# A fused four-stage transformer kernel: two tokens per step of the recurrence, the spectral norms by one scan, and a new order of the work

## The chip, the cores and the metric

The kernel runs on the eight cores of one Trainium2 chip. Each core takes one of eight sequences of 512 tokens by 128 features, and the cores exchange nothing. The metric is the device time in microseconds (us) of the slowest core. Before the change it is 99.76 us, the median of three runs.

## The reference, cut to what matters

```python
x = layernorm(x + attention(x))       # 16 heads of 8, causal softmax, low-rank keys and values, W_O
x = layernorm(x + gelu(x@U1@V1 + b1) @ U2 @ V2 + b2)          # rank 32, hidden 512
x = layernorm(x + recurrence(x))      # below
x = layernorm(x + (silu(x@Wg.T) * (x@Wu.T)) @ Wd.T)           # integer weights / 127, hidden 384

def spectral_normalize(W):            # for W_A, W_B, W_C (128 x 128)
    u = ones / sqrt(128)
    for _ in range(10):
        v = W.T @ u; v = v / (norm(v) + 1e-12)
        u = W @ v;   u = u / (norm(u) + 1e-12)
    v = W.T @ u; v = v / (norm(v) + 1e-12)
    return W / (u @ (W @ v))
def recurrence(x):                    # A, B, C spectrally normalised
    h = h @ A.T + x_t @ B.T           # for t = 0 .. 511
    return hs @ C.T
```

## The kernel before

The 512 tokens are four tiles of 128. All compute instructions are written out by hand, one list per engine; each engine works through its list in order, and semaphores join the lists. What stands late in a list waits for all that stands ahead of it. The order of the work is set by these five lists alone (TensorE: the calls from `s1(0)` on at the end of the block; GpSimd, ScalarE and VectorE: the calls at the end of their blocks; SyncE: the DMAs).

**Start (0 to 11 us).** TensorE makes `keep_warm` matmuls on zeros (`WARM_START`, L814) until the first weights are in, folds low-rank weights (L828), multiplies `xT` by the weights (L832, L833), and picks heads out of queries and keys in three bf16 parts (`select`, L822), with more `keep_warm` matmuls between (`WARM_HIGH`, `WARM_MID`).

**Attention (11 to 58 us).** Four quads of four heads. For each quad, ten tiles of scores (`s1`, with the causal mask added by `mask1`, L979 and L980) are reduced to row maxima by VectorE (`reduce`, 40 of them); the maxima are split in two bf16 parts (`hi`, `lo`), transposed on TensorE (`max_t`) and put into the query operand, either by copies (`DIRECT` pairs, `copy_max`) or by a copy and two DMAs (`BOUNCED` pairs, `bounce`). Ten tiles of transposed scores (`s2`) then go through ScalarE's exponential (`exp`, L575), GpSimd's mask (`mask`, L485) and the matmuls with the values (`pv`, L1022). The values themselves (`values`, L886) are made between the first `s1` tiles. Four warm-up matmuls stand ahead of score tiles 12, 14, 16 and 18 (`WARM_TILES`).

Between these runs the spectral normalisation: `spectral(1)` to `(5)` make powers of the matrices on vectors, `spectral(6)` (L931) gathers 21 squared norms for each of the three matrices on three partitions, GpSimd takes their roots in three instructions (`roots`, L457) and then makes 21 dependent steps, one instruction each (`scale`, L468), and three more (`sigma`); `spectral(7)` (L934) spreads the result, and ScalarE scales the matrices (`scale_w`, L564).

**After attention (58 us on).** All matmuls are float32, 128 by 128, each recorded as two. The transposed contexts go back (`last_ctx_t`, `ctx_back`), then each stage does for each tile: the residual into the PSUM bank by a matmul with the identity (`residual`, L1092, L1094, L1096), the branch on top (`branch`), VectorE's statistics (`moments` L749, `aggr`), GpSimd's inverse root (`root`, L494), VectorE's normalisation (`norm`, L758), a transpose (`transpose`, L1131) and its copy (`copy_t`; `copy_b` adds the bias `b2` once more for the residual of stage 1).

The recurrence is a scan by doubling over the 512 tokens: after `input(i)` (B x for tile i), `level(k, q)` multiplies the states of tile q shifted back by 2^k tokens by A^(2^k) (L1196), and VectorE's `add(k, q)` (L776) adds. The tiles need 7, 8, 9 and 9 levels (`LEVELS`), 33 in all. `power(k)` squares the matrix and its transpose (L1142, L1147), eight times. The last stage has, for each tile, three matmuls each of `gate` (L1206), `up` (L1213) and `branch(3, i)` (L1113), ScalarE's silu and VectorE's `product`.

## Time and profile before

| | |
|---|---|
| median of 3 runs | 99.76 us (99.56 to 99.91) |
| profiled execution, its time | 99.67 us |
| its slowest core, first to last instruction | 98.1 us |
| spans of the eight cores | 97.3 to 98.1 us |
| busy: TensorE / VectorE / ScalarE / GpSimd | 91.1 / 66.9 / 52.6 / 44.8 us |
| last matmul of the last branch ends | 94.5 us |

The time of an execution contains the span and about 1.6 us around it. "Busy" of TensorE is the time in which at least one matmul is under way. In a timeline, PEld is TensorE's weight load and PE its matmul; a 128 by 128 float32 matmul is two records of each.

### The profile page before, as it was taken

To read this page: it belongs to the slowest core of one execution; us is meant where nothing else is said; L and a number is where in the kernel's file an instruction comes from. 1 tells how busy PE (TensorE), PEld (TensorE's weight loads), DVE (VectorE), ACT (ScalarE), POOL (GpSimd) and SP (SyncE) were. 2 spreads that over 40 slices of the span, in tenths; PEclk is the share of its full clock that TensorE was granted. 3 is DMA by queue.
4 is the path that set the end of the run, shared out by engine and by line. 5 is a ranking of instruction groups with operands and counts; after the bars stand their busy time and mean duration, and the time that the engine had idled before them with its cause. 6 is when DMAs were issued, how large, how long until landed. Compare 5 with 4: busy or idle time off the path is not lost.

```text
span 98.1 us, 2414 instructions; the slowest of 8 cores (97.3 to 98.1 us)
## 1 busy us (share of the span) xinstructions
PE 91.1 (93%) x806; PEld 61.0 (62%) x807; DVE 66.9 (68%) x201; ACT 52.6 (54%) x124; POOL 44.8 (46%) x106
## 2 busy tenths in 40 slices
PE   4999899999999999999989799999999999999950
PEld 1343346466768244435245258888789999999940
DVE  3878789998739849999313224994437799766661
ACT  3147763482548737968969488137866710323300
POOL 6504991012986809998897700440242002232240
PEclk9999999999999669999999999999999999999998
DMA  2451665162000000000210000000000000000001
GB/s 9 144 173 47 116 95 75 12 168 79 2 3 8 0 2 4 1 8 0 57 33 0 0 0 0 7 0 0 0 0 0 7 3 0 0 0 7 27 27 53
DMA packets 2787, 2.86 MB, mean 29 GB/s; under 512 B 856, under 2 KB 2232, under 8 KB 2776
## 3 DMA queue, kind: packets, MB, share of 16 engines
q1 hardware_dynamic: 2344, 2.06, 9.5%
q0 software_dynamic: 288, 0.40, 2.1%
q10 hardware_dynamic: 144, 0.26, 0.7%
q8 instruction: 7, 0.11, 0.5%
q14 instruction: 4, 0.03, 0.1%
HBM read 1.64 MB, written 0.26 MB: 19 GB/s over the span
## 4 chain that ended last, share of the span: by engine, by line
PE 65%; POOL 17%; issue 5%; DVE 5%; DMA 3%; ACT 2%; POOLq 1%; ACTq 0%
POOL scales L468 7%; PE bank_s L1196 6%; POOL probs L485 4%; PE bank_s L1157 4%; PE bank_ctx L1022 3%; PE bank_misc L900 3%; POOL nrm L457 3%; DMA w<-w_in 3%; PE bank_s L1206 3%; PE bank_s L822 3%; PE bank_s L958 2%; PE bank_misc L1196 2%; PE bank_misc L1142 2%; PE bank_s L1113 2%; PE bank_s L1096 2%
## 5 line engine op out<-in xcount | busy, mean ns | idle before, releaser
L575 ACT ACTIVATE probs<-bank_s 128x512 f32<-128x512 f32 x40 | 21.7, 597 | 6.8 <-PE bank_s L1000 2.9
L494 POOL TENSOR_TENSOR rstd<-mv,minus_half 128x1 f32<-128x1 f32 x16 | 8.7, 550 | 30.6 <-DVE mv L755 30.5
L690 DVE TENSOR_REDUCE row_max<-bank_s 128x4 f32<-128x512 f32 x16 | 10.6, 686 | 2.4 <-PE bank_s L980 2.4
L1022 PE MATMUL bank_ctx<-probs,v_aug 128*9 128x512 f32 (+3 forms) x128 | 11.8, 462 | 0.3 <-POOL probs L485 0.3
L688 DVE TENSOR_REDUCE row_max<-bank_s 128x1 f32<-128x512 f32 x16 | 10.3, 683 | 1.3 <-PE bank_s L980 1.3
L485 POOL TENSOR_SCALAR_AFFINE_SELECT probs<-probs 128x512 f32<-128x512 f32 x12 | 7.4, 630 | 1.3 <-ACT probs L575 1.3
L979 PE MATMUL bank_s<-causal_x,ident_x 64*128 64x256 bf16 (+1 forms) x40 | 8.0, 259 | 0.0
L758 DVE TENSOR_SCALAR xn<-bank_s,mv,rstd 128x128 f32<-128x128 f32 x16 | 6.4, 403 | 1.9 <-POOL rstd L494 1.9
L749 DVE BATCH_NORM_STATS2 stats<-bank_s 128x6 f32<-128x128 f32 x16 | 4.7, 296 | 4.2 <-PE bank_s L1106 3.4
L468 POOL TENSOR_SCALAR scales<-scales,eps_scaled,nrm 3x1 f32<-3x1 f32 x20 | 6.6, 332 | 1.6
L776 DVE TENSOR_TENSOR h_sb<-bank_s,h_sb 128x128 f32<-128x128 f32 x24 | 6.3, 290 | 0.9 <-PE bank_s L1196 0.7
L606 ACT ACTIVATE hid<-bank_s,b 128x128 f32<-128x128 f32 x16 | 4.5, 376 | 4.6 <-PE bank_s L1157 4.6
L1196 PE MATMUL bank_s<-h_sb,pw 128*128 128x128 f32 x42 | 6.9, 277 | 0.0
L980 PE MATMUL bank_s<-causal_x,ident_x 64*128 64x128 bf16 (+1 forms) x40 | 6.6, 209 | 0.0
L692 DVE TENSOR_REDUCE row_max<-bank_s 128x2 f32<-128x512 f32 x8 | 5.3, 685 | 1.7 <-PE bank_s L980 1.7
...
L822 PE MATMUL bank_s<-parts,sel 128*128 128x512 bf16 x20 | 5.5, 378 | 0.4 <-DVE parts L661 0.2
L1196 PEld LDWEIGHTS bank_s<-h_sb,pw 128*128 128x128 f32 x42 | 5.7, 191 | 0.0
L958 PE MATMUL bank_s<-qk 50*128 50x512 bf16 x16 | 5.5, 411 | 0.3 <-DVE qk L668 0.3
L457 POOL TENSOR_TENSOR nrm<-nsq,halves 3x7 f32<-3x7 f32 x3 | 4.4, 1488 | 2.3 <-ACT nsq L513 2.3
L997 PE MATMUL bank_s<-qk 50*128 50x512 bf16 x16 | 4.9, 380 | 0.0
L960 PE MATMUL bank_s<-qk 50*128 50x384 bf16 x16 | 4.8, 328 | 0.1
...
## 6 DMA issues: line engine op xcount, KB each, us to landing
...
qk<-max_rows SPq DMA_DIRECT2D x12, 2.0 KB
...
```

What stands on the lines that cost most here:

```text
L457: nc.gpsimd.tensor_tensor(nrm[:, cols], nsq[:, cols], halves[:, cols], ALU.pow)._wait_ge(s_spr, 6).then_inc(s_po, 1)
L468: nc.gpsimd.tensor_scalar(scales[:, k:k + 1], before, eps_scaled[:, :], nrm[:, k:k + 1], ALU.mult, ALU.add)._wait_ge(s_po, k + 3).then_inc ...
L485: nc.gpsimd.affine_select(out=blk, in_=blk, compare_op=ALU.is_ge, fill=0.0, base=0, pattern=[[0, HPQ], [1, P]], channel_multiplier=-1)._wa ...
L494: nc.gpsimd.tensor_tensor(rstd[:, stage, i:i + 1], mv[:, stage, i, 1:2], minus_half[:, :], ALU.pow)._wait_ge(s_aggr[stage], i + 1).then_in ...
L575: nc.scalar.activation(prob_tile(n, kind, pp, u), bank_s2[:, k % 3, :], ACT.Exp, scale=SCALE)._wait_ge(s_s2, k + 1).then_inc(s_exp, 1)
L688: best = v.tensor_reduce(row_max[:, n, FIRST_MAX + 3, pp, u:u + 1], scores, AX_X, ALU.max)
L690: best = v.tensor_reduce(row_max[:, n, 0:THIRDS + 1, pp, u], scores.rearrange("p (t c) -> p t c", c=P), AX_X, ALU.max)
L822: return mm(bank, sel[0:SELECTED_ROWS, w, part, p, :], parts[0:SELECTED_ROWS, PARTS * w + part, :], start=(part == 0), stop=(part == PARTS ...
L958: mm(dst, operand(0, n, pp, u, 3 * P, SEQ), operand(1, n, pp, u, 0, SEQ), start=True, stop=False)
L979: mm(blocks, picked(u, 0), causal_x[rows, HALF * u:HALF * u + P].unsqueeze(1).to_broadcast([HALF, nb, P]), start=False, stop=False)
L1022: last = mm(bank_ctx[32 * h:32 * h + HD + 1, j * P:SEQ], v_aug[:, j, HPQ * n + h, :], prob_block(n, j, h), start=(j == 0), stop=(j == KEY_ ...
L1196: mm(STATE[q][:, 0:P], mT, state(at, q, d), start=True, stop=True)._wait_ge(s_state[q], k + 1).then_inc(s_level[q], 1)
```

## The change

- **Pairs of steps.** Tiles 2g and 2g+1 hold the even and the odd tokens of half g of the sequence (`tokens`, a stride of two where `xT` and `ctxT` are read). The recurrence runs over the odd tokens alone with A squared, in two groups of 128 instead of four tiles: `input(g)` is two matmuls, `level(k, g)` uses `pw[k]`, the groups have 7 and 8 levels. The even tokens' outputs are made by `direct(i)` with CB plus the identity and `branch(2, i)` with CA, shifted by one state. `products` makes AB, CB and CA during attention, from a fifth scaled matrix.
- **Norms by one scan.** `spectral(6)` puts all 63 squared norms on 63 partitions, one GpSimd instruction takes the roots, `pick_roots` and a new `spectral(7)` put them back on three partitions, and one VectorE scan (`norms`) replaces the 21 `scale` steps. `spectral(8)` spreads the result; the five `scale_w` move from ScalarE to GpSimd. The selecting matrices are made by two VectorE reductions at the start.
- **Small spectral results** of `spectral(1)` to `(5)` stand in the last quarter of the context bank, no longer in the misc bank.
- **Last quad.** Pair (3, 0) becomes `DIRECT`; VectorE copies its maxima.
- **Residuals** of stage 1 are added by VectorE (`add_residual`) from `xn` plus bias, and the bias is added by GpSimd (`bias`) with `b2` as a full 128 by 128 tensor; the four residual matmuls of that stage go. Stages 0, 2 and 3 keep theirs (in stage 2 two of them are inside `direct`).
- **New orders** on TensorE, GpSimd, ScalarE and VectorE. The matmuls for the values take the places of `WARM_HIGH` and `WARM_MID`; `WARM_TILES` is empty; `WARM_START` is 6. Four of the nine `dequant` instructions of GpSimd move behind attention.
- Semaphores are one per tile where they were counts.

```diff
+RESIDUAL_ON_PE = tuple((a, b) for a in (2, 3) for b in range(BLK))
...
-LEVELS = (7, 8, 9, 9)
-POWERS = max(LEVELS) - 1
+LEVELS = (7, 8)
+POWERS = max(LEVELS)
...
-DIRECT = ((0, 0), (3, 1))
+DIRECT = ((0, 0), (3, 0), (3, 1))
...
-WARM_START, WARM_FOLD, WARM_HIGH, WARM_MID = 5, 1, 2, 1
-WARM_TILES = (12, 14, 16, 18)
+WARM_START, WARM_FOLD = 6, 1
+WARM_TILES = ()
...
+        def tokens(x, i):
+            first = i // 2 * 2 * P + i % 2
+            return x[:, first:first + 2 * P - 1:2]
...
+            def roots():
+                nc.gpsimd.tensor_tensor(nrm[:, :], nsq[:, :], halves[0:3 * NORMS, :], ALU.pow)._wait_ge(s_spr, 6).then_inc(s_po, 1)
...
+            def pick_roots():
+                pool.wait_ge(s_picks, 2)
+                nc.gpsimd.tensor_scalar(picked_nrm[:, :], pick[:, :], nrm[:, 0:1], None, ALU.mult)._wait_ge(s_po, 1).then_inc(s_po, 1)
...
-            def scale(k):
-                if k == 0:
-                    pool.wait_ge(s_gain, 2)
-                before = ones[0:3, 0:1] if k == 0 else scales[:, k - 1:k]
-                nc.gpsimd.tensor_scalar(scales[:, k:k + 1], before, eps_scaled[:, :], nrm[:, k:k + 1],
-                                        ALU.mult, ALU.add)._wait_ge(s_po, k + 3).then_inc(s_po, 1)
...
+            def scale_w(to):
+                src, m = ((0, 0), (3, 0), (4, 1), (5, 2), (1, 1))[to]
+                nc.gpsimd.tensor_scalar(wn[:, to, :], wabc[:, src, :], rsig[:, m:m + 1], None, ALU.mult)._wait_ge(s_spr, 8).then_inc(s_wn, 1)
...
+            def bias(i):
...
+                nc.gpsimd.tensor_tensor(x_b[:, i, :], xn[:, 0, i, :], b2[:, :], ALU.add)._wait_ge(s_norm[0][i], RESULT).then_inc(s_xb, 1)
...
+                                        ALU.pow)._wait_ge(s_norm[stage][i], VARIANCE).then_inc(s_norm[stage][i], 1)
+            hi(0, 0); lo(0, 0); hi(0, 1); lo(0, 1); dequant(5); gains(); hi(1, 0); lo(1, 0); odd_products();
+            even_products(); mask(0, 0); hi(1, 1); lo(1, 1); roots(); pick_roots(); mask(0, 1); mask(0, 3);
+            mask(0, 2); hi(2, 0); lo(2, 0); sigma(0); sigma(1); dequant(1); sigma(2); mask(1, 0); dequant(6);
+            lo(2, 1); scale_w(0); mask(1, 1); scale_w(1); mask(1, 3); scale_w(2); mask(1, 2); dequant(2);
+            scale_w(3); scale_w(4); mask(2, 0); dequant(8); mask(2, 1); mask(2, 3); hi(3, 1); mask(2, 2);
+            root(0, 0); root(0, 1); dequant(3); bias(0); root(0, 2); bias(1); dequant(4); root(0, 3); bias(2);
+            bias(3); root(1, 0); dequant(0); root(1, 1); root(1, 2); root(1, 3); root(2, 0); root(2, 1);
+            dequant(7); root(2, 2); root(2, 3); root(3, 0); root(3, 1); root(3, 2); root(3, 3)
...
+            exp(35); exp(36); exp(37); exp(38); exp(39); copy_power(0); gelu_table(); copy_ctx_back(1);
+            copy_power(1); copy_t(0, 0); copy_power(2); gelu(0); gelu(1); copy_low(0); gelu(2); copy_low(1);
+            copy_power(3); gelu(3); copy_low(2); copy_power(4); copy_low(3); copy_t(1, 1); copy_input(0);
+            copy_power(5); copy_t(1, 2); silu_table(); copy_input(1); copy_power(7); silu(0); silu(1);
+            silu(2); silu(3)
...
+            v.tensor_reduce(pick[:, :], ident[0:3 * NORMS, 0:3 * NORMS].rearrange("p (m k) -> p m k", m=3), AX_X, ALU.add).then_inc(s_picks, 1)
+            v.tensor_reduce(same_power[:, :], ident[0:3 * NORMS, 0:3 * NORMS].rearrange("p (m k) -> p k m", m=3), AX_X, ALU.add).then_inc(s_picks, 1)
...
+            def norms():
+                dve.wait_ge(s_gain, 2)
+                v.tensor_tensor_scan(scales[:, :], eps_scaled[:, 0:1].to_broadcast([3, NORMS]), misc[0:3, 0:NORMS], 1.0,
+                                     ALU.mult, ALU.add)._wait_ge(s_spf, 7).then_inc(s_spr, 1)
...
+                src = BRANCH[stage][i][:, 0:P] if in_bank(stage, i) else z[:, stage - 1, i, :]
+                v.tensor_scalar(xn[:, stage, i, :], src, mv[:, stage, i, 0:1], rstd[:, stage, i:i + 1],
+                                ALU.subtract, ALU.mult)._wait_ge(s_norm[stage][i], DEVIATION).then_inc(s_norm[stage][i], 1)
...
+            def add_residual(stage, i):
...
+                before = x_b[:, i, :] if stage == 1 else xn[:, stage - 1, i, :]
+                v.tensor_tensor(z[:, stage - 1, i, :], BRANCH[stage][i][:, 0:P], before, ALU.add)._wait_ge(s_y[stage], i + 1).then_inc(s_z[stage - 1], 1)
...
+                products = POWER[:, 0:3 * P].rearrange("p (i c) -> p i c", i=3)
+                dve.wait_ge(s_const, 2)
+                v.tensor_copy(products_sb[:, 0:3:2, :], products[:, 0:3:2, :])._wait_ge(s_prodd, 1).then_inc(s_prod, 1)
+                v.tensor_tensor(products_sb[:, 1, :], products[:, 1, :], ident[:, :], ALU.add).then_inc(s_prod, 1)
...
+            def add(k, g):
+                v.tensor_tensor(state(min(k + 1, LEVELS[0]), g), STATE[g][:, 0:P], state(k, g), ALU.add)._wait_ge(s_level[g], k + 1).then_inc(s_state[g], 1)
...
+            reduce(24); inverse_root(); reduce(25); reduce(26); norms(); reduce(27); reduce(28); reduce(29);
+            comb(2, 1); hi(2, 1); reduce(30); reduce(31); copy_ctx(0); reduce(32); reduce(33); reduce(34);
+            reduce(35); comb(3, 0); hi(3, 0); lo(3, 0); reduce(36); copy_max(3, 0, 0); copy_max(3, 0, 1);
+            reduce(37); copy_products(); reduce(38); reduce(39); ctx_recip(0); comb(3, 1); lo(3, 1);
+            ctx_norm(0); copy_max(3, 1, 1); ctx_recip(1); copy_ctx(2); ctx_norm(1); ctx_recip(2); ctx_norm(2);
+            copy_last_ctx(0); copy_last_ctx(1); last_ctx_recip(0); last_ctx_norm(0); last_ctx_recip(1);
+            copy_ctx_back(0); last_ctx_norm(1); moments(0, 0); aggr(0, 0); moments(0, 1); aggr(0, 1); norm(0, 0);
+            norm(0, 1); moments(0, 2); aggr(0, 2); moments(0, 3); copy_t(0, 1); aggr(0, 3); norm(0, 2);
+            copy_t(0, 2); norm(0, 3); copy_t(0, 3); add_residual(1, 0); moments(1, 0); aggr(1, 0);
+            add_residual(1, 1); moments(1, 1); aggr(1, 1); norm(1, 0); norm(1, 1); add_residual(1, 2);
+            copy_t(1, 0); moments(1, 2); aggr(1, 2); add_residual(1, 3); moments(1, 3); aggr(1, 3); norm(1, 2);
+            add(0, 0); norm(1, 3); add(1, 0); copy_t(1, 3); add(2, 0); copy_power(6); add(3, 0); add(0, 1);
+            add(4, 0); add(1, 1); add(5, 0); add(2, 1); add(6, 0); add(3, 1); moments(2, 0); aggr(2, 0); add(4, 1);
+            moments(2, 1); aggr(2, 1); add(5, 1); norm(2, 0); add(6, 1); copy_t(2, 0); add(7, 1); norm(2, 1);
+            moments(2, 2); copy_t(2, 1); moments(2, 3); aggr(2, 2); norm(2, 2); product(0); aggr(2, 3);
+            copy_t(2, 2); product(1); norm(2, 3); moments(3, 0); copy_t(2, 3); aggr(3, 0); product(2);
+            moments(3, 1); aggr(3, 1); product(3); norm(3, 0); moments(3, 2); aggr(3, 2); moments(3, 3);
+            aggr(3, 3); norm(3, 1); norm(3, 2); norm(3, 3)
...
-            keep_warm(bank_s1[:, 2, :], WARM_HIGH)
+            value(0); value(1)
...
-            keep_warm(bank_s1[:, 2, :], WARM_MID)
+            value(2); value(3).then_inc(s_qkv, 1)
...
-                        last = mm(misc[:, m * width:(m + 1) * width], matrix[:, m, :], us[:, m, first:first + width],
+                        last = mm(small_results[:, m * width:(m + 1) * width], matrix[:, m, :], us[:, m, first:first + width],
...
+                    mm(misc[0:3 * NORMS, 0:1], moments_sb[:, :, :].rearrange("p m k -> p (m k)"), ones[:, 0:1], start=True, stop=True).then_inc(s_spf, 1)
+                elif i == 7:
+                    mm(misc[0:3, 0:NORMS], picked_nrm[:, :], same_power[:, :], start=True, stop=True)._wait_ge(s_po, 2).then_inc(s_spf, 1)
...
+                        last = mm(dst, state(LEVELS[0], i // 2, 1), products_sb[:, 2, :], start=False, stop=True)
...
+                        last = mm(dst, state(LEVELS[0], i // 2), wn[:, 3, :], start=not in_bank(stage, i), stop=True)
+                    last._wait_ge(s_state[i // 2], LEVELS[i // 2] + 1)
...
+            def direct(i):
+                pe.wait_ge(s_prod, 2)
+                branch_bank(2, i)
+                mm(BRANCH[2][i][:, 0:P], x_t[:, 1, i, :], products_sb[:, 1, :], start=True, stop=False)._wait_ge(s_tc[1][i], 1)
...
+            def products():
+                use_misc("products", 0)
+                for to, (left, right) in enumerate(((4, 1), (4, 3), (0, 3))):
+                    last = mm(POWER[:, to * P:(to + 1) * P], wn[:, left, :], wn[:, right, :], start=True, stop=True)
...
+                if k < POWERS - 1:
+                    mm(POWER[:, 0:P], mT, m, start=True, stop=True)
...
+                mm(STATE[g][:, 0:P], products_sb[:, 0, :], x_t[:, 1, 2 * g, :], start=True, stop=False)._wait_ge(s_tc[1][2 * g], 1)
+                mm(STATE[g][:, 0:P], wn[:, 2, :], x_t[:, 1, 2 * g + 1, :], start=False, stop=True)._wait_ge(s_tc[1][2 * g + 1], 1).then_inc(s_in, 1)
...
-                mm(STATE[q][:, 0:P], mT, state(at, q, d), start=True, stop=True)._wait_ge(s_state[q], k + 1).then_inc(s_level[q], 1)
+                if g == 0 or k >= LEVELS[0]:
+                    pe.wait_ge(s_pw, k + 1)
+                if g == 1:
+                    pe.wait_ge(s_state[0], k + 1)
+                mm(STATE[g][:, 0:P], pw[:, k, 1, :], state(k, g, 1 << k), start=True, stop=True)._wait_ge(s_state[g], k + 1).then_inc(s_level[g], 1)
...
+            s1(0); mask1(0); s1(1); s1(2); mask1(1); select1(0, 2); mask1(2); s1(3); mask1(3); select1(1, 2);
+            s1(4); s1(5); mask1(4); mask1(5); s1(6); mask1(6); select1(0, 3); fold_w1(); s1(7); s1(8); s1(9);
...
+            s2(5); s1(20); s1(21); mask1(20); s2(6); spectral(6); mask1(21); s1(22); s2(7); mask1(22);
+            s2(8); s1(23); mask1(23); pv(0, 0); max_t(1, 1); s1(24); s2(9); s1(25); mask1(24); spectral(7);
+            mask1(25); s2(10); s1(26); s2(11); mask1(26); pv(0, 1); s2(12); s1(27); mask1(27); s1(28);
+            s2(13); s2(14); mask1(28); s1(29); mask1(29); max_t(2, 0); s1(30); s2(15); pv(0, 3); s1(31);
+            mask1(30); s2(16); s1(32); mask1(31); s2(17); s2(18); spectral(8); pv(0, 2); mask1(32); s1(33);
+            s1(34); s2(19); mask1(33); mask1(34); max_t(2, 1); pv(1, 0); s2(20); s2(21); s1(35); s1(36);
+            mask1(35); s2(22); pv(1, 1); pv(1, 3); s2(23); mask1(36); s1(37); s2(24); max_t(3, 0); s1(38);
+            mask1(37); s2(25); s2(26); pv(1, 2); s2(27); s2(28); products(); mask1(38); s2(29); s1(39);
+            s2(30); mask1(39); ctx_t(0); s2(31); s2(32); s2(33); pv(2, 0); max_t(3, 1); pv(2, 1); pv(2, 3);
+            s2(34); s2(35); s2(36); ctx_t(1); pv(2, 2); s2(37); s2(38); s2(39); pv(3, 0); pv(3, 1); ctx_t(2);
+            pv(3, 3); pv(3, 2); power(0); last_ctx_t(0); last_ctx_t(1); residual(0, 0); ctx_back(0);
+            residual(0, 2); residual(0, 1); branch(0, 0); ctx_back(1); branch(0, 1); power(1); residual(0, 3);
+            branch(0, 2); branch(0, 3); transpose(0, 0); power(2); transpose(0, 1); hidden(0); hidden(1);
+            transpose(0, 2); power(3); low(0); hidden(2); transpose(0, 3); branch(1, 0); low(1); hidden(3);
+            branch(1, 1); low(2); power(4); transpose(1, 0); branch(1, 2); low(3); transpose(1, 1); branch(1, 3);
+            input(0); power(5); level(0, 0); residual(2, 1); transpose(1, 2); level(1, 0); transpose(1, 3);
+            power(6); level(2, 0); input(1); level(3, 0); level(0, 1); level(4, 0); level(1, 1); level(5, 0);
+            level(2, 1); level(6, 0); direct(0); level(3, 1); branch(2, 0); branch(2, 1); level(4, 1); power(7);
+            level(5, 1); level(6, 1); transpose(2, 0); direct(2); level(7, 1); up(0); branch(2, 2);
+            residual(2, 3); transpose(2, 1); branch(2, 3); gate(0); up(1); gate(1); residual(3, 0);
+            transpose(2, 2); branch(3, 0); up(2); transpose(2, 3); residual(3, 2); residual(3, 1); gate(2);
+            branch(3, 1); gate(3); up(3); residual(3, 3); branch(3, 2); branch(3, 3)
```

## Rows read from the trace of the kernel before

**Rows 1.** The page, part 1: busy time of each engine.
```profile
PE 91.1 (93%) x806; PEld 61.0 (62%) x807; DVE 66.9 (68%) x201; ACT 52.6 (54%) x124; POOL 44.8 (46%) x106
```

**Rows 2.** Stretches, core 4: length, busy PE, PEld, DVE, ACT, POOL, granted clock, DMA.
```profile
11.90:45.90 34.00, 33.78 (x333) 18.73 (x332) 28.44 (x58) 21.04 (x47) 21.19 (x50) 0.95 0.17 35
36.70:58.20 21.50, 20.53 (x246) 9.30 (x242) 12.24 (x28) 17.13 (x37) 17.60 (x39) 1.00 0.05 12
74.00:94.50 20.50, 20.50 (x180) 20.16 (x178) 15.65 (x60) 6.60 (x18) 3.84 (x8) 1.00 0.03 8
```

**Rows 3.** The chain that ended last: start us, us, what.
```profile
5.09 0.43 PE bank_misc L814
...
16.30 1.09 PE bank_ctx L886 x8
...
21.60 0.32 PE bank_s L814
...
27.99 0.21 PE bank_s L814
...
32.87 1.71 PE bank_ctx L1022 x8
...
84.37 0.67 PE bank_s L1206 x6
```

**Rows 4.** The page, part 5: groups of instructions, busy us, mean ns.
```profile
L494 POOL TENSOR_TENSOR rstd<-mv,minus_half 128x1 f32<-128x1 f32 x16 | 8.7, 550 | 30.6 <-DVE mv L755 30.5
L690 DVE TENSOR_REDUCE row_max<-bank_s 128x4 f32<-128x512 f32 x16 | 10.6, 686 | 2.4 <-PE bank_s L980 2.4
...
L749 DVE BATCH_NORM_STATS2 stats<-bank_s 128x6 f32<-128x128 f32 x16 | 4.7, 296 | 4.2 <-PE bank_s L1106 3.4
L468 POOL TENSOR_SCALAR scales<-scales,eps_scaled,nrm 3x1 f32<-3x1 f32 x20 | 6.6, 332 | 1.6
```

**Rows 5.** Waits: who waited for whom, us in total, times, longest.
```profile
PE bank_misc L934 <- POOL dsig L480: 0.5, 1, 0.5
```

**Rows 6.** Groups by line and form, core 4: busy us, mean ns.
```profile
L931 PE MATMUL bank_misc<-moments_sb,pick 128*3 128x21 f32 x6 | 0.3, 195 | 0.0
```

**Rows 7.** Timeline, 58 to 65 us: start us, us, engine, line.
```profile
58.28 0.76 DVE L734 COPY ctx_sb<-bank_ctx 128x256 f32<-128x256 f32 x2 [3.27 <-PE bank_ctx L1022]
...
59.03 0.25 PEld L1061 LDWEIGHTS bank_s<-ident,ctx_sb 128*128 128x128 f32 x2
...
63.58 0.40 DVE L758 TENSOR_SCALAR xn<-bank_s,mv,rstd 128x128 f32<-128x128 f32 x1
...
64.03 0.14 PEld L1131 LDWEIGHTS bank_ctx<-ident,xn 128*128 128x128 f32 x1 [0.38 <-DVE xn L758]
...
64.22 1.86 PEld L1157 LDWEIGHTS bank_s<-x_t,w 128*128 128x128 f32 x16
```

**Rows 8.** Timeline, 73 to 85 us: levels and the adds behind them.
```profile
73.92 0.30 PEld L1196 LDWEIGHTS bank_s<-h_sb,wn 128*128 128x128 f32 x2
...
83.66 0.30 PEld L1196 LDWEIGHTS bank_misc<-h_sb,pw 128*128 128x128 f32 x2
83.66 0.48 PE L1196 MATMUL bank_misc<-h_sb,pw 128*128 128x128 f32 x2
...
84.18 0.29 DVE L776 TENSOR_TENSOR h_sb<-bank_misc,h_sb 128x128 f32<-128x128 f32 x1 [0.28 <-PE bank_misc L1196]
```

**Rows 9.** Timeline, 92 us to the end: the tail.
```profile
93.02 1.50 PE L1113 MATMUL bank_s<-wf,hid 128*128 128x128 f32 x12
...
95.75 0.41 DVE L758 TENSOR_SCALAR xn<-bank_s,mv,rstd 128x128 f32<-128x128 f32 x1 [0.26 <-POOL rstd L494]
```

**Rows 10.** Stretch 32 to 36 us of core 4, columns as in rows 2.
```profile
32.00:36.00 4.00, 4.00 (x33) 1.48 (x31) 2.46 (x5) 2.01 (x6) 1.98 (x5) 0.59 0.01 1
```

**Rows 11.** Spans and granted clocks of two cores.
```profile
core 1: 97.9 us, clock 0.994
...
core 3: 97.3 us, clock 1.000
```

402 lines of the change are left out of this document (174 added, 228 removed).

## The prediction

> **What bounds the kernel now.** I read the page first: TensorE is busy 93% of the span, the others at most 68% [rows 1]. Then the stretches: from 11.9 to 45.9 us TensorE is busy 33.8 of 34.0 us, from 74.0 to 94.5 us all of 20.5; VectorE has 5.6 us free in the first and 4.9 in the second [rows 2]. "Busy" alone could hide waiting, so I read the chain: three 128 by 128 float32 matmuls follow each other in 0.67 us, so one takes 0.222 [rows 3]. From the first `gate` (84.37 [rows 3]) to the last `branch` (ends at 94.5) the list holds 44 such matmuls and 3 transposes: 44 x 0.222 = 9.8 us, in 10.15 us; the rest, 0.12 each, is what a transpose costs. TensorE is the bound there, not only busy. Only at the end of attention does something else hold it: the 21 serial steps on GpSimd (0.33 us each [rows 4]), for which TensorE idles 0.5 us [rows 5].
>
> **The sum is made against the profiled execution, 99.67 us**; the median is 99.76, so 0.1 more.
>
> **Start.** A sixth warm-up matmul at 0.43 us [rows 3] stands ahead of the first fold. It costs 0.43 if the weights are there already, nothing if they are late; they come while the fifth has just ended. I take 0.2.
>
> **Attention.** Taken from TensorE: the values, 1.09 us, now in the places of three warm-up matmuls, where TensorE waited for ScalarE and VectorE anyway; four warm-up matmuls, two at 0.32 and two at 0.21, 1.06 us [rows 3]; the idle time before the spread, 0.5; two of the three matmuls of `spectral(6)`, 0.2 of the 0.3 us of that row [rows 6]. Added: `products`, 3 x 0.222 = 0.67; the new `spectral(7)`, between nothing and 0.22, taken at 0.22 as the nearest row of a small float32 matmul runs no shorter; three more transposes for pair (3, 0), between nothing and 0.2, left out against its two DMAs. Sum: -2.85 + 0.89 = -1.96. The cover: VectorE takes up about 2 us more (one 512-wide context copy at the 0.69 of a 512-wide reduction [rows 4], two maxima copies, products and scan), and has 5.6 free in that stretch; GpSimd gets five scalings for twenty steps. But TensorE also idled 1.0 us in 36.7 to 58.2, in handovers that tighter lists can widen; I give back 0.4. With the 0.2 of the start, **-1.4**, between 0 (VectorE's list sets the pace) and -3.
>
> The serial steps themselves (21 x 0.33, and gaps, some 9 us of GpSimd) I cost at only 0.5: masks and score tiles go on beside them. A scan's duration no row shows; between nothing and the 0.69 of a 512-wide reduction I take 0.3 for its 21 elements, and it hides among 40 reductions. What is queued behind it: VectorE's `reduce(27)`, if GpSimd's root of 63 numbers is late. Ahead of that root stand a mask, `hi` and `lo`; TensorE has about 3 us of other work between `spectral(6)` and `(7)`, the root path (copy, root 0.55, pick 0.33) needs 1.5.
>
> **From the last context to the MLP.** Today `last_ctx_t` loads at 59.03 behind four residual matmuls, though the copies that it needs began at 58.28 and last 0.76 for both halves; the first `hidden` loads at 64.22 [rows 7]. In the new list only `power(0)` (0.44) stands ahead, so the transposes start 0.3 earlier. VectorE then does no power copies between `moments` and `norm`, and GpSimd's first root (0.55 [rows 4]) starts after one tile's statistics, not two; but VectorE now makes one context copy itself. Step by step, from 58.21, the end of `pv`: `power(0)` to 58.65; transposes from 58.75, the first half normalised at 59.75, turned back and copied by VectorE (0.4) at 60.65; branch to 61.2; statistics and aggregate to 61.8; two roots to 62.95; `norm(0, 1)` (0.40 [rows 7]) to 63.4; transposed, and `hidden(0)` at 63.65: -0.55. From there to the first level, 9.7 us of full TensorE: four residual matmuls go (0.89), one second input matmul comes (0.22), -0.67. Against it, each tile has one more VectorE step, an add of 0.29 [rows 8], and the first group waits for tile 1 too: +0.22. **-1.0 at the first level.** GpSimd's four late dequants and four bias adds stand between the roots. I take each at a root's 0.55, nothing if they fall into its idle 30.6 us [rows 4]; the last root of stage 0 then comes 1.2 us later, but the matmul that needs it stands behind twelve of `hidden` (2.7 us) and those of `low` and `power`.
>
> **The recurrence.** 33 levels, 4 inputs, 4 branches, 4 residuals, 45 matmuls, become 15, 4, 4 and 4 (two direct, two residual), 27: 18 x 0.222 = 4.0 us less, and one of the powers' 16 matmuls goes. But now it is a chain. A level that had waited began its weight load at 83.66, and its add began at 84.18, 0.52 later [rows 8]; the add takes 0.29, and a load follows its releaser by 0.05 (a norm from 63.58 to 63.98, the load at 64.03 [rows 7]): **one round is 0.87 us** with rounding, in which the two groups give TensorE only 0.44 of work. The second group starts when tile 3 is normalised and transposed: `branch(1, 3)` ends 0.9 before the first level; add, statistics, root and norm take 0.29 + 0.3 + 0.55 + 0.4 [rows 4, 7, 8], the aggregate, the transpose and its copy are taken at 0.3 each, in all 2.4; VectorE's queue adds some 0.4, the input (0.44) and its copy 0.7. That puts `level(0, 1)` 3.0 us behind `level(0, 0)`. Seven rounds bring `level(7, 1)` to 3.0 + 6.1 = 9.1; `transpose(2, 0)` and `direct(2)` stand ahead of it and wait for `norm(2, 0)`, 0.2; its matmul 0.22: 9.5 us. Behind it stand 43 matmuls and 3 transposes, 9.95 us, and about 0.4 of waits (VectorE's list puts products and copies ahead of `norm(2, 2)` and `norm(2, 3)`). From first level to last branch: 19.85 us for 94.52 - 73.92 = 20.6 [rows 8, 9]. **-0.75.** Of 4 us taken off TensorE, 3.3 come back as waits.
>
> Here the Trainium skill would have it otherwise ("TensorE: Matmul & The Clock Gate", section "Step-by-step: what each phase is for"): TensorE may pull a weight load ahead of matmuls under way. The row does not show it: load and matmul of the waiting level begin together. By that rule a round would be a load of 0.11 shorter and the time 0.8 us less, an estimate.
>
> **Tail.** Today the last norm starts 1.2 us behind the last branch, when its root is done [rows 9]; behind it comes only its DMA. Now `norm(3, 1)` and `norm(3, 2)`, 0.40 each, stand behind the last statistics, and the last norm waits 0.15 for them.
>
> **Sum:** 99.67 - 1.4 - 1.0 - 0.75 + 0.15 = 96.67. One term is left open: five of the eight cores, the slowest among them, run 32 to 36 us at a granted 0.59, which is 1.2 GHz for most of it [rows 10], though TensorE was busy ahead of it. Of the cores without it one has a span 0.8 us below the slowest and one 0.2 [rows 11]. Less work and another order can move or remove it: between 0 and -0.8; I take -0.2. **96.5 us.**
>
> **Rivals.**
> *TensorE stays the bound.* If the handovers cost nothing, the 23 matmuls behind attention (5.1 us) and 1.8 net before it all count: 99.67 - 6.9 = 92.8. For it: rows 2. Against: the round of 0.87. Below my range from 94.2 down; chance 0.10.
> *Attention gives nothing.* VectorE's extra 2 us, and the scores' round from `s1` over the reduction (0.69) to the bank, pace it. 99.67 - 1.6 = 98.1. For: VectorE is busy 28.4 of 34 us. Against: it idles 5.6. Chance 0.14; inside my range.
> *The clock falls and stays: slower.* Today TensorE is never idle in 74 to 94.5 and the granted clock is 1.00. The change puts some 3.5 us of gaps into the levels and takes the four warm-up matmuls from attention. At the lower level a matmul takes twice 0.222. If the 43 matmuls behind the last level run so, they cost 9.6 more: 106.1. It decides from 14 slow matmuls on (3.2 / 0.222). For: the stretch at 0.59 shows that the clock can fall amid dense work, and `pv(0, 0)` took 1.71 us there [rows 3]. Against: each gap is about 0.4 us, with work between. Chance 0.06. The same page of the Trainium skill ("Part 1: The HAM clock gate") says that the throttled clock is the default and activity releases it, which speaks for this rival; rows 10 do not fit it, TensorE being busy before and in them.
> *The change doesn't do what it says*: the new norm path is late, spread and products stall TensorE by 3 us, and nothing is gained: 99.7, chance 0.03.
>
> **Chances and range.** Forecast 0.67 (95 to 98), and as above. My unknowns: attention 0 to -3, the clock dip 0 to -0.8, a round 0.8 to 0.95 (seven: -0.5 to +0.6; above by VectorE's queue). 94.2 to 98.8 leaves out the first rival, the slow one and a little, 2 in 10. Faster by over 0.3%, about what a measurement of this kernel can tell from no change: 0.90; within 0.3%: 0.03; slower: 0.07.
>
> **What would show it.** Right: L886's group at 7 to 9 us; `hidden(0)` at about 62; some 9.5 us from first to last level, TensorE busy about two thirds in it, two adds each 0.87 us; then 10.3 us dense to the last branch; granted clock 1.00 there. Attention ending near 56.8. Wrong: attention ending at 58 or later with VectorE full; TensorE waiting for GpSimd before the two new spectral matmuls; a level round above 1 us; a granted clock below 1 behind 70 us.

## The result, and the profile after

The changed kernel takes **100.3 us** (median of 7 runs, 100.0 to 101.88) where the kernel before takes 99.65 (7 runs, 99.45 to 99.91). The ratio is 1.0051, with a 95% interval of 1.0027 to 1.0075: **slower by 0.5%**, a small loss that the interval just separates from nothing. (A program on eight cores has a second, slower state in some of its executions; the ratio is taken over the four executions of seven outside it, 100.0 to 100.33, and so is below 100.3 / 99.65.) The forecast was 96.5. The profiled execution took 100.09 us with a longest span of 98.5, so 1.6 lie around the span, as before (99.67 and 98.1).

The page, of core 1, the slowest: busy time, and further down the granted clock in 40 slices of 2.46 us.

```profile
PE 91.3 (93%) x762; PEld 59.7 (61%) x762; DVE 66.0 (67%) x192; ACT 50.1 (51%) x113; POOL 39.5 (40%) x91
...
PEclk9999999999955559999999999999999999999999
```

TensorE has 44 matmul instructions less than in [rows 1] and yet is busy 0.2 us longer: some of its work got slower. Slices 12 to 15, 27 to 37 us, are at a granted 0.5. The spans and mean clocks of four of the eight cores:

```profile
core 1: 98.5 us, clock 0.948
core 2: 95.2 us, clock 0.974
...
core 4: 95.0 us, clock 0.974
...
core 6: 97.6 us, clock 0.941
```

Before, all cores lay between 97.3 and 98.1. Now the spans spread from 95.0 to 98.5, in two groups by the clock: six cores (mean 0.974 to 0.981) end at 95.0 to 96.5, two (0.941 and 0.948) at 97.6 and 98.5. Which cores are slow changes from run to run (cores 2 and 5 in the third, core 3 in the fourth, at 98.7 and 98.8). The metric is the slowest core, so one or two in eight are enough. Stretches of core 1, columns as in [rows 2], the granted clock third from the end:

```profile
24.00:28.00 4.00, 4.00 (x36) 3.10 (x36) 3.09 (x7) 2.27 (x7) 0.46 (x2) 0.87 0.01 1
28.00:32.00 4.00, 4.00 (x26) 2.67 (x28) 1.98 (x4) 2.12 (x5) 0.92 (x3) 0.50 0.02 5
32.00:36.00 4.00, 4.00 (x31) 1.51 (x27) 2.06 (x5) 1.84 (x6) 2.63 (x7) 0.50 0.01 5
36.00:40.00 4.00, 3.88 (x41) 1.87 (x44) 3.53 (x8) 2.90 (x6) 2.50 (x7) 0.85 0.01 1
```

and of core 4:

```profile
28.00:32.00 4.00, 3.91 (x32) 1.96 (x32) 3.49 (x7) 2.73 (x7) 2.57 (x8) 0.59 0.03 7
32.00:36.00 4.00, 3.92 (x48) 1.96 (x43) 3.01 (x7) 3.02 (x7) 2.76 (x8) 0.98 0.01 3
36.00:40.00 4.00, 4.00 (x54) 2.00 (x53) 3.82 (x9) 3.49 (x10) 3.35 (x8) 1.00 0.01 1
```

A granted 0.50 is 1.2 GHz, half of 2.4. Core 1 runs at it from 26.9 to 37.2 us, core 6 for as long; the other six for 3.4 us each. (Cores 2, 4 and 7 fall once more after 93.5 us, about 2 us behind their last matmul, where it costs nothing; such a fall at the very end is left out below.) Before, five cores had 3.4 us of it behind 31.8 us [rows 10] and three had none. TensorE is counted busy 3.88 to 4.00 of 4 us in all of core 1's stretches: the fall is in no row of idle time.

**Core 4 against core 4**, both with 3.4 us at the low level, is the comparison in which the clock cancels. Core 4 after, timeline: start us, us.

```profile
55.23 0.84 PE L1071 MATMUL bank_ctx<-probs,v_aug 128*9 128x128 f32 x16
...
61.51 1.86 PEld L1229 LDWEIGHTS bank_s<-x_t,w 128*128 128x128 f32 x16
...
71.44 0.30 PEld L1264 LDWEIGHTS bank_s<-h_sb,pw 128*128 128x128 f32 x2
...
72.32 0.30 PEld L1264 LDWEIGHTS bank_s<-h_sb,pw 128*128 128x128 f32 x2 [0.29 <-DVE h_sb L823]
...
80.61 0.49 PE L1264 MATMUL bank_s<-h_sb,pw 128*128 128x128 f32 x2
...
90.45 0.86 PE L1178 MATMUL bank_ctx<-wf,hid 128*128 128x128 f32 x6
...
92.54 0.41 DVE L790 TENSOR_SCALAR xn<-bank_ctx,mv,rstd 128x128 f32<-128x128 f32 x1
```

The last context matmuls end at 56.07, for 58.21. The first `hidden` loads at 61.51, for 64.22 [rows 7]. The first level stands at 71.44, for 73.92 [rows 8], the last at 80.61. The last branch ends at 91.31, for 94.52, and the last norm starts 1.23 later, for 1.23 [rows 9]. The span is 95.0, for 98.1: 3.1 us less, and the sum had 3.0. The levels stand 0.87 apart. The part that was counted came out nearly as counted in total, though not term by term; the cores with the long low stretch gave it back.

```profile
61.51:71.45 9.94, 9.63 (x95) 7.84 (x93) 5.63 (x24) 6.68 (x25) 5.34 (x11) 1.00 0.01 2
71.45:81.10 9.65, 9.05 (x56) 7.19 (x56) 6.38 (x24) 2.70 (x6) 2.15 (x4) 1.00 0.01 3
81.10:91.30 10.20, 10.20 (x90) 9.95 (x88) 6.57 (x22) 1.96 (x4) 2.25 (x5) 1.00 0.01 2
```

Here the three intervals behind attention are dense but for 0.3, 0.6 and 0 us, all at a clock of 1.00.

### The profile page after: what moved, and what is told of

Read it like the earlier page. It is cut to its first block, busy times and chain, and to the rows that moved or that the text cites. A ratio compares the mean times of both kernels' runs of the same rounds, so it can differ in the third digit from the quotient of the medians.

```text
span 98.5 us, 2310 instructions; the slowest of 8 cores (95.0 to 98.5 us)
## 1 busy us (share of the span) xinstructions
PE 91.3 (93%) x762; PEld 59.7 (61%) x762; DVE 66.0 (67%) x192; ACT 50.1 (51%) x113; POOL 39.5 (40%) x91
## 4 chain that ended last, share of the span: by engine, by line
PE 82%; DVE 8%; issue 3%; ACT 2%; POOL 1%; POOLq 1%
PE bank_ctx L1071 11%; PE bank_s L1264 6%; PE bank_s L1229 4%; PE bank_ctx L948 4%; PE bank_s L1026 3%; PE bank_s L1044 3%; PE bank_misc L859 3%; PE bank_s L867 3%; PE bank_s L1285 3%; PE bank_s L1046 3%; PE bank_s L1005 2%; PE bank_misc L1097 2%; PE bank_s L1007 2%; PE bank_s L1011 2%; PE bank_s L1027 2%
## 5 line engine op out<-in xcount | busy, mean ns | idle before, releaser
L711 DVE TENSOR_REDUCE row_max<-bank_s 128x1 f32<-128x512 f32 x16 | 10.8, 687 | 2.3 <-PE bank_s L1027 2.3
L1026 PE MATMUL bank_s<-causal_x,ident_x 64*128 64x256 bf16 (+1 forms) x40 | 10.4, 281 | 0.0
L1027 PE MATMUL bank_s<-causal_x,ident_x 64*128 64x128 bf16 (+1 forms) x40 | 8.4, 225 | 0.0
L1005 PE MATMUL bank_s<-qk 50*128 50x512 bf16 x16 | 6.4, 425 | 0.4 <-DVE qk L691 0.3
L537 ACT ACTIVATE pw<-bank_misc 128x256 f32<-128x256 f32 (+1 forms) x7 | 2.6, 373 | 7.6 <-PE bank_misc L1219 7.6
L823 DVE TENSOR_TENSOR h_sb<-bank_s,h_sb 128x128 f32<-128x128 f32 x15 | 4.4, 291 | 3.1 <-PE bank_s L1264 2.1
L1044 PE MATMUL bank_s<-qk 50*128 50x512 bf16 x16 | 5.9, 437 | 0.0
L1264 PEld LDWEIGHTS bank_s<-h_sb,pw 128*128 128x128 f32 x30 | 4.5, 188 | 2.4 <-DVE h_sb L823 1.2
L1007 PE MATMUL bank_s<-qk 50*128 50x384 bf16 x16 | 5.8, 371 | 0.0
L1046 PE MATMUL bank_s<-qk 50*128 50x384 bf16 x16 | 5.5, 349 | 0.0
L1026 PEld LDWEIGHTS bank_s<-causal_x,ident_x 64*128 64x128 bf16 x40 | 3.9, 102 | 2.2 <-issue 1.6
L790 DVE TENSOR_SCALAR xn<-bank_s,mv,rstd 128x128 f32<-128x128 f32 x11 | 4.3, 402 | 1.3 <-POOL rstd L521 1.1
```

The costliest lines, as they stand in the source:

```text
L711: best = v.tensor_reduce(row_max[:, n, FIRST_MAX + 3, pp, u:u + 1], scores, AX_X, ALU.max)
L1005: mm(dst, operand(0, n, pp, u, 3 * P, SEQ), operand(1, n, pp, u, 0, SEQ), start=True, stop=False)
L1026: mm(blocks, picked(u, 0), causal_x[rows, HALF * u:HALF * u + P].unsqueeze(1).to_broadcast([HALF, nb, P]), start=False, stop=False)
L1027: mm(blocks[:, :, HALF:P], picked(u, 1), causal_x[rows, HALF * u:HALF * (u + 1)].unsqueeze(1).to_broadcast([HALF, nb, HALF]), start=False, ...
L1044: last = mm(dst, operand(1, n, pp, u, 0, P), operand(0, n, pp, u, 0, SEQ), start=True, stop=not in_psum)
L1046: mm(dst[:, 0:3 * P], operand(1, n, pp, u, P, 2 * P), operand(0, n, pp, u, P, SEQ), start=True, stop=not in_psum)
```

## The experiments

**What the clock depends on.** The granted clock of each core in each run was read in stretches of 1 us; "low" below is the time at 1.2 GHz. The first run asks whether the warm-up matmuls do it.

```diff
-WARM_TILES = ()
+WARM_TILES = (12, 14, 16, 18)
```

> The changed kernel with the four warm-up matmuls of attention put back (score tiles 12, 14, 16, 18), nothing else. Theory A (the warm-up matmuls taken away let TensorE's clock stay at 1.2 GHz for about 10 us in some cores of the changed kernel): no core has more than one low stretch of about 3.5 us, the slowest span falls from 98.5 to 95.0 to 96.5 plus up to 1.06 for the four matmuls, so a time of 97.5 to 98.5 for the changed kernel's 100.3, 1 to 2% faster than the kernel before. Rival B (the new order of the work, whatever is warmed, makes the long low stretch): two cores or so of each execution still show a mean clock of 0.94 to 0.95, and the time is 100.3 to 101.3. Rival C (the four matmuls cover idle time only): the same clock as B and 100.3.

Measured: 100.93 us, ratio 1.0102 (1.0027 to 1.0177). The 10.2 us stretch is gone, but seven of the eight cores now have 6.8 us and one 3.4; spans 98.6 to 99.3 and 96.9. Theory A misses: the longest low time of a core is shorter, but the eight cores together have 51 us of it where the changed kernel has 41, and nothing is won. Rival B has the time right (100.3 to 101.3) and the clock wrong: no core is at 0.94 to 0.95. The opposite edit in the kernel before:

```diff
-WARM_TILES = (12, 14, 16, 18)
+WARM_TILES = ()
```

> The kernel before with its four warm-up matmuls in attention taken away, nothing else of the change. Theory A: long low stretches appear in some cores (a mean clock near 0.95 for 0.98), and the slowest core pays about 3.5 us for up to 1.06 saved: 101 to 102.5. Rival B (the order of the work makes it): the clock stays at 0.978 to 1.000, and the time is 98.7 to 99.7.

Measured: 103.89 us (median of 6; five lie in 103.81 to 103.93, one took 144.64), 4.2% above the 99.74 measured beside it, and more than the 101 to 102.5 expected. Cores, and stretches of core 2:

```profile
core 2: 102.3 us, clock 0.933
...
core 6: 96.1 us, clock 1.000
```

```profile
24.00:28.00 4.00, 3.95 (x33) 3.21 (x31) 3.36 (x8) 2.04 (x5) 2.97 (x8) 0.91 0.03 10
28.00:32.00 4.00, 4.00 (x26) 2.50 (x24) 1.25 (x2) 1.59 (x4) 2.38 (x6) 0.50 0.00 1
32.00:36.00 4.00, 4.00 (x27) 3.35 (x28) 2.08 (x5) 1.73 (x6) 2.10 (x5) 0.50 0.02 5
36.00:40.00 4.00, 4.00 (x31) 1.47 (x26) 1.76 (x4) 1.63 (x5) 1.53 (x4) 0.50 0.01 1
```

Three cores are low for 13.7 us, two for 3.4 twice, one for 3.4 once, and two never; those two end at 96.1 and 97.1, where the profiled cores of the kernel before end at 97.3 to 98.1. **Taking the four matmuls away is thus enough to bring a loss**, without anything else of the change. In the cores where it never comes they were worth up to 1.2 us, about the 1.06 at which the rows priced them.

```diff
-WARM_TILES = ()
+WARM_TILES = tuple(range(12, 22))
```

> The changed kernel with a warm-up matmul ahead of each of the ten score tiles 12 to 21. Theory A, if more of the same does more: the low stretch is short or gone in every core, which saves 1.7 us more than e1 in the best case, against six more matmuls of 0.21 to 0.32 us (1.3 to 1.9): 96.5 to 99. Rival B: long low stretches stay, and the ten matmuls cost 2.1 to 3.2 on top of 100.3: 101 to 103.5.

Measured: 104.48 us, ratio 1.0456 (1.0397 to 1.0514). Seven cores never go low and end at 97.9 to 98.6; core 6 has 10.2 us and ends at 102.8. So ten do hold the clock in most cores, for some 3.4 us of path, and one core is enough to spoil it (in the other five executions two to four cores are at mean clocks of 0.947 to 0.965): as a cure this costs more than it saves. The expectation of 96.5 to 99 left such cores out.

```diff
-            value(0); value(1)
+            keep_warm(bank_s1[:, 2, :], WARM_HIGH)
...
-            value(2); value(3).then_inc(s_qkv, 1)
+            keep_warm(bank_s1[:, 2, :], WARM_MID)
...
-select1(0, 3); fold_w1();
+select1(0, 3); values(); fold_w1();
```

> The changed kernel with the four value matmuls back inside attention (1.09 us) and the three warm-up matmuls back in their place at 7 to 9 us. If the values moved to 7 to 9 us bring what the sum of the prediction says, TensorE gets 1.09 us more in attention: a core with a short low stretch goes from 95.0 to 96.1, the time to about 101.4 if the long stretch stays. Rival D (the taken values are what lets the clock stay low): no mean clock below 0.96, and a time of 97.5 to 99.

Measured: 100.71 us, ratio 1.0084 (1.0046 to 1.0121). Two cores without any low time end at 95.7 and 95.9; the others have 6.8 us, five of them 3.4 at 20 to 24 us and 3.4 at 33 to 38. Rival D's time (97.5 to 99) misses too: no core has 10.2 us of low time any more, but six have 6.8, and together the eight have as much as in the changed kernel (41 us).

**Narrow matmuls.** What is TensorE doing ahead of the fall? Timeline of core 1 of the changed kernel, some matmuls of the spectral steps 2, 4 and 5:

```profile
21.75 0.91 PE L964 MATMUL bank_ctx<-m 128*128 128x128 f32 x6
...
26.14 0.83 PE L948 MATMUL bank_ctx<-us,m 128*128 128x4 f32 x6
...
27.77 1.44 PE L948 MATMUL bank_ctx<-us,m 128*128 128x4 f32 x6
```

Steps 2 to 5 take 128 by 128 float32 weights, and 1, 2 or 4 columns of data: six passes in 0.80 to 0.83 us, where six with 128 columns take 0.91 (the first row, of step 2). They start at 20.1 to 21.6 us for 23.3 to 25.3 before, and in seven cores the fall comes 0.8 to 2.6 us behind the end of step 5; in core 1 it comes between 4 and 5, at 26.9, and step 5 lasts 1.44. Before, the five cores that fall do so 0.6 to 0.8 us behind step 5. So the columns were repeated, without more instructions (the end of the call is cut; `small`, which reads the results, takes the first repeat):

```diff
-    last = mm(small_results[:, m * width:(m + 1) * width], matrix[:, m, :], us[:, m, first:first + width],
+    last = mm(small_results[:, m * 40:(m + 1) * 40], matrix[:, m, :],
+              us[:, m, first:first + width].unsqueeze(1).to_broadcast([P, 40 // width, width]),
```

> The changed kernel, with the twelve narrow matmuls of the spectral steps 2 to 5 (1, 2 or 4 columns against a 128 by 128 float32 weight) made 40 columns wide by repeating their columns; the repeats are not read. The changed kernel has these steps packed into 20.3 to 27.5 us, right ahead of the fall of the clock at 27 to 31 us; the kernel before has them at 24.0 to 32.0, right ahead of its fall at 32.2. Theory E (TensorE counts as little used in steps whose matmuls mostly load weights, and the packing of these steps lets the clock fall and stay low): fewer or shorter low stretches than the changed kernel, at next to no added TensorE time (a group of six passes took 0.83 with 1 to 4 columns and 0.91 with 128): slowest span 93.5 to 97, time 95.5 to 98.5. Rival (only real extra matmuls, or another place of them, matter): spans 95.0 to 98.5 and the time 100.3 as in the changed kernel.

Measured: 99.25 us, ratio 0.9933 (0.9897 to 0.9969). Cores 3 and 4 never go low and end at 94.6 and 95.2, three cores have 3.4 us (95.6 to 95.8), three 10.2 (97.3 to 97.7). That is 1 us less than the changed kernel's 100.3, and still outside the 95.5 to 98.5 expected. Within one execution, then, 3.4 us at the low level cost 0.8 us, and 10.2 cost 2.7.

Then steps 4 and 5 wider still, over the whole bank:

```diff
-    last = mm(small_results[:, m * 40:(m + 1) * 40], matrix[:, m, :],
+    bank, n = (bank_ctx[:, :], 160) if width == 4 else (small_results, 40)
+    last = mm(bank[:, m * n:(m + 1) * n], matrix[:, m, :],
```

> As the run with 40 columns, but the six matmuls of steps 4 and 5 are 160 columns wide, over the whole bank. Theory E: at least as few low stretches, the time 95.5 to 98; the width costs up to 0.1 us a group. If 40 columns do nothing and 160 do much, the width itself is what acts. Rival: 100.3.

Measured: **97.01 us**, ratio 0.9710 (0.9652 to 0.9768).

```profile
core 1: 94.3 us, clock 0.996
core 2: 95.5 us, clock 1.000
```

Core 2, stretches and a group of step 4:

```profile
28.00:32.00 4.00, 3.88 (x41) 2.48 (x43) 3.39 (x7) 2.90 (x9) 1.46 (x5) 1.00 0.02 5
32.00:36.00 4.00, 4.00 (x50) 1.86 (x42) 3.72 (x9) 3.10 (x8) 3.56 (x10) 1.00 0.02 6
```

```profile
26.55 1.09 PE L950 MATMUL bank_ctx<-us,m 128*128 128x160 f32 x6
```

No core goes low (the 0.996 is the end of the program, behind the last matmul), and in none of the four executions is a core's mean clock below 0.993; all spans of this one lie in 94.3 to 95.5. A group costs 1.09 us for 0.83, so 0.5 in all, and the time is 3.3 below the changed kernel's. The rival, 100.3, is out. With only steps 4 and 5 widened:

```diff
-                bank, n = (bank_ctx[:, :], 160) if width == 4 else (small_results, 40)
+                bank, n = (bank_ctx[:, :], 160) if width == 4 else (small_results, width)
```

> The changed kernel with the six matmuls of the spectral steps 4 and 5 made 160 columns wide, steps 2 and 3 narrow as the change has them. If the two steps right ahead of the fall are what decides, the clock is at 1.00 in all or nearly all cores, the spans are 94.3 to 95.5 and the time 96.8 to 97.3, as with all four steps widened (97.01). If all four count together, some cores have a low stretch and the time is 98 to 100.

Measured: **96.91 us**, ratio 0.9727 (0.9710 to 0.9744), no low time in any core, spans 94.1 to 95.4. The two steps are enough, and this is the lowest median measured, though not apart from the 97.01. Two things go with the columns in this edit: the two groups last 0.26 us longer each, and their results lie over the whole bank and not in its last quarter. They were not tried without the columns.

```diff
-WARM_TILES = ()
+WARM_TILES = (13, 15, 18, 19)
```

> The changed kernel with four warm-up matmuls as in the first experiment, but ahead of score tiles 13, 15, 18 and 19, that is right behind the spectral steps 2, 3, 4 and 5. Theory E: the place matters little, only the sum of wide and narrow work: two low stretches of 3.4 us as with the four at 12, 14, 16, 18, time 100.5 to 101.2. Rival F (a warm-up matmul right behind the steps keeps the clock up): one low stretch or none in every core, spans of 95 to 97, time 97 to 98.8. In both, if the four cost 1.9 us as they did at 12, 14, 16, 18 (a full-clock span of 95.2 against 93.3), they stand in the round of scores and reductions and not in idle time.

Measured: 101.06 us, ratio 1.0117 (1.0024 to 1.0211). Three cores have no low time (95.9 to 96.0), three 6.8 us (97.3 to 97.7), two 10.2 (99.3 and 99.4). Theory E has the time right (100.5 to 101.2) and the two low stretches in three cores of eight; rival F misses. The place right behind the steps is not better. The three spans without low time put four warm-up matmuls at 1.0 us, against 94.96 as the mean of the widened kernel: the 1.9 of the expectation came from taking 1.7 us off the changed kernel's 95.0 for its low time, which costs less than that.

**The same widening in the kernel before.**

```diff
-    last = mm(misc[:, m * width:(m + 1) * width], matrix[:, m, :], us[:, m, first:first + width],
+    n = 160 if width == 4 else 40
+    last = mm(misc[:, m * n:(m + 1) * n], matrix[:, m, :],
+              us[:, m, first:first + width].unsqueeze(1).to_broadcast([P, n // width, width]),
```

> The kernel before, its spectral matmuls of steps 2 and 3 made 40 and of steps 4 and 5 160 columns wide as in the run that gave 97.01 us; its four warm-up matmuls stay. If width is what keeps the clock up, the low stretch at 32 to 36 us is gone in all cores: spans of 97.3 to 97.9 as its cores without one have, so 98.9 to 99.6. Then the widened changed kernel is 1.9 to 2.6 us ahead of it at a granted clock of 1.00 on both sides. Rival (widening gives the change's kernel 2.7 us by something else than the clock): this one gains as much, 97 us.

Measured: 99.88 us, ratio 1.0019 (0.9983 to 1.0054). No core goes low, and it gains nothing: spans 96.9 to 98.4. This excludes that widening helps by something else than the clock. What it won from the 3.4 us of the kernel before may just have paid for matmuls that are 0.5 us longer; that would fit, and was not measured apart.

```diff
-WARM_TILES = (12, 14, 16, 18)
+WARM_TILES = ()
```

> The same, with the four warm-up matmuls of attention taken away too. Without the widening this took the kernel before from 99.74 to 103.89 us, with up to 13.7 us at the low clock. If the warm-up matmuls are there only to hold the clock and width can hold it in their place: no low stretch, spans 96.3 to 97.3 (up to 1.06 less), 97.9 to 98.9. If the width is not enough without them: low stretches in some cores and 100 to 104.

Measured: 99.99 us, ratio 0.9988 (0.9926 to 1.0050). Seven cores never go low in attention and end at 96.1 to 97.5; core 5 falls at 24.5, ahead of step 3, is low for 10.2 us and ends at 100.9. The six executions differ: three took 99.15 to 99.4, one 100.58, and two, each with one such core, 102.44 and 102.71. The width holds most of what the four matmuls held, not all.

**Terms of the sum**, on the widened kernel, where the clock is out of the way.

```diff
-RESIDUAL_ON_PE = tuple((a, b) for a in (2, 3) for b in range(BLK))
+RESIDUAL_ON_PE = tuple((a, b) for a in (1, 2, 3) for b in range(BLK))
...
-add_residual(1, 0); moments(1, 0);
+moments(1, 0);
...
-branch(1, 0);
+residual(1, 0); branch(1, 0);
```

(and so for tiles 1 to 3, and the four `bias` steps of GpSimd go)

> The widened changed kernel (97.01 us), with the first FFN's four residuals back on TensorE (an identity matmul of x and one of a row of ones with the bias row for each tile) in place of VectorE's four adds and GpSimd's four bias adds. By the prediction's sum the four identity matmuls are worth 0.89 and each add takes 0.22 to 0.29 of the path, so this is 0.7 slower with the ones-row matmuls coming on top (up to 0.9): 97.7 to 98.6. Rival (from the first hidden matmul to the first level the path runs over the GELUs, copies and roots and not over TensorE, which is why this interval did not get shorter in the changed kernel, 9.94 for 9.70 us): 96.8 to 97.4.

Measured: 100.24 us, 3.2 above the widened kernel (against before 1.0049, 1.0030 to 1.0069), and above the 97.7 to 98.6 expected. The rival falls: what TensorE gets more lengthens the way from `hidden` to the levels. Timeline of core 0, the identity matmul, the ones-row matmul and the branch:

```profile
64.94 0.39 PE L1151 MATMUL bank_s<-ident,x_t 128*128 128x128 f32 x2
65.25 0.48 PE L1155 MATMUL bank_s<-b,ones 1*128 1x128 f32 x2
65.67 0.49 PE L1167 MATMUL bank_s<-v,low_rank 128*128 128x128 f32 x2
```

From the ones-row matmul to the branch behind it pass 0.42 us, and 0.31 from the identity matmul to the ones-row one: 0.73 a tile, 2.9 for four. As the mean of eight cores, from the first `hidden` to the first level it takes 12.5 us for 9.9, nearly all of that. I had priced the ones-row at 0.22 at most; it is twice that. The other 0.8 came behind the first level (20.4 for 19.6 to the last branch); which wait it is was not followed.

> The widened changed kernel with the four value matmuls back in attention and the three warm-up matmuls at 7 to 9 us. By the prediction's sum 1.09 us slower: 98.1, if the clock stays at 1.00 in all cores. If the values' place is what cost or gave clock (without the widening this edit had a low stretch at 20 to 24 us as well): low stretches in some cores and 98.5 to 100.5. If the path there runs over VectorE's reductions, 97.0 to 97.4.

The edit is that of the earlier run with the values. Measured: 100.14 us, 3.1 above the widened kernel. Five cores never go low and have a mean span of 96.3, 1.3 above the mean of the widened kernel (1.09 forecast). Three go low for 3.4 us at 20.5 to 25 us and end at 98.0 to 98.6, so the time is in the second range expected (98.5 to 100.5):

```profile
core 0: 96.3 us, clock 1.000
...
core 6: 98.6 us, clock 0.983
```

Core 6, a stretch:

```profile
20.00:24.00 4.00, 3.85 (x28) 2.16 (x26) 2.72 (x7) 1.40 (x3) 0.00 (x0) 0.63 0.46 152
```

The same 3.4 us cost about 2 here and 0.8 at 29 to 34 us in the run with 40 columns: what a low stretch costs depends on where it falls. And with this edit some cores of the profiled executions fall at 20 to 21.5 us, widened or not, and without it none of the changed kernel does: the new place of the values, which the sum priced as time alone, acts on the clock as well.

```diff
-WARM_START, WARM_FOLD = 6, 1
+WARM_START, WARM_FOLD = 5, 1
```

> The widened changed kernel (97.01 us) with five warm-up matmuls at the start in place of six. By the prediction's term the sixth costs 0.2 us (0.43 if the weights are there already, nothing if they are late): 96.6 to 96.9 here. If the weights are late anyway: 97.0. If the clock falls without it in the start or in attention: 98 or more, with a mean clock below 0.98 in some core. It also measures the widened version a second time.

Measured: 97.28 us (96.55 to 98.63), ratio 0.9742 (0.9693 to 0.9792), no low time in the profiled execution. The four runs scatter by more than the sixth matmul could cost, so its term stays unmeasured. The traces speak for a small one. With six the first fold starts at 3.92 us in all eight cores. With five it starts at 3.51 to 4.06, 3.78 as the mean, and in four cores it waits for its weights, as in core 0:

```profile
3.99 1.22 PE L877 MATMUL bank_s<-w 128*128 128x256 f32 x2 [0.29 <-DMA w<-w_in]
```

## Why the prediction was wrong

**The step that failed** is the open term for the clock: "between 0 and -0.8; I take -0.2". Every number in it was a gain. The clock cost instead: in two of eight cores 10.2 us at 1.2 GHz, where the slowest had 3.4, and these two set the time. Without this term the sum is 96.67; the widened kernel, whose clock holds, takes 97.01 and the changed one 100.3, so the term was about +3.3 for -0.2. Against the mean span of 94.96 of the widened kernel, core 1 of the changed one is 3.5 us longer. I had a sufficient cause in hand, in the rival that "takes the four warm-up matmuls from attention", and priced those matmuls in the sum as 1.06 us of pure saving. They were worth that, and in the kernel before they held the clock as well.

**The rival that fits in sign was put in the wrong place.** "The clock falls and stays" was placed in the gaps of the levels, at 106.1 us and a chance of 0.06. There the clock is 1.00. The 3.5 us of gaps that I counted are 0.6 us of idle time in the trace (TensorE busy 9.05 of 9.65 us, where the sign for right said two thirds): the 56 passes at 0.11 would fill 6.2 us, but a level's matmul that waits for its add is counted as 0.49 us and not as 0.22. So it is not shown what gaps of that size would do. The clock fell where TensorE shows no gap, in attention, among matmuls that load many weights for few columns. The mark for wrong that I gave, "a granted clock below 1 behind 70 us", came only behind the last matmul, in three cores, at no cost; the loss came under "attention ending at 58 or later" (59.6 in core 1, 56.1 in core 4), though without VectorE full.

The prediction cited the Trainium skill, "TensorE: Matmul & The Clock Gate", "Part 1: The HAM clock gate", that activity releases the throttle, and I read rows 10 as against it, since TensorE was busy. My reading was too quick: the same instructions with 160 columns in place of 4 kept the clock at 1.00, and "busy" in the profile was full either way, so that a full "busy" is no evidence against the rule. The same page, section "HAM oscillation — how this bites in real kernels", ties the fall to idle gaps of TensorE; here it came with TensorE counted busy 4.00 of 4 us, in core 1, both in the stretch in which it fell and in the next.

**The other steps**, on means over eight cores at a clock of 1.00 (widened changed kernel against widened kernel before, starts of the same instructions):

| step | forecast | measured |
|---|---|---|
| start and attention, to the last context matmul | -1.4 | -1.85 |
| from there to `hidden(0)` | -0.55 | -0.50 |
| `hidden(0)` to the first level | -0.45 | +0.10 |
| first level to last branch | -0.75 | -0.67 |
| tail | +0.15 | +0.22 |
| span | -3.0 | -2.7 |

That the sum comes near is partly luck: attention gave 0.45 more than forecast, and the way from `hidden` to the first level 0.55 less.

*Attention* gave more than I took, by about the 0.4 that I had given back for handovers. The values are right (1.3 for 1.09, the other way round), the four warm-up matmuls too (1.0 for 1.06), and GpSimd has 1% of the chain that ended last, for 17%.

*`hidden` to the first level* was mis-sized, and it is the waits that were, not the count. The lists have 92 passes there for 98, three matmuls fewer, as counted: 0.67 us. The interval is yet 0.10 longer, so about 0.8 us of waits came in, where I had allowed 0.22. Core 4 after shows the two longest, at the weight loads of a transpose and of a branch of the MLP:

```profile
68.73 0.14 PEld L1198 LDWEIGHTS bank_s<-ident,xn 128*128 128x128 f32 x1 [0.36 <-DVE xn L790]
...
70.04 0.30 PEld L1165 LDWEIGHTS bank_s<-v,low_rank 128*128 128x128 f32 x2 [0.33 <-ACT low_rank L537]
```

The first waits for VectorE's normalised tile, behind the added residual, the second for ScalarE's copy of the low-rank result. The page counts only 0.3 us of them as idle, as a matmul's counted time runs on into the wait.

*The recurrence* came as forecast: a round of 0.87, 9.2 us from first to last level for 9.5, a dense 10.2 behind it. The rule on weight loads pulled ahead, cited in the prediction, would have made the round 0.76; the levels at 71.44, 72.32 and 73.19 do not show it.

**What stays open.** Why some cores of one execution fall for 3.4 us, some for 10.2 and some not at all, with the same instructions, is not settled; they start these steps up to 1.5 us apart. Nor is it shown whether the columns themselves or what went with them (0.26 us a group, the whole bank) keep the clock up, though with 40 columns, in the same quarter of the bank and at 0.03 us a group, part of it was held already. Nor is it shown how the loss divides between the warm-up matmuls and the new order: the first alone costs the kernel before 4 us, but putting them back does not mend the changed one, and its order was not tried by itself.
